# Edges and sort of a graph kernel: softplus halves stacked on 96 partitions, four filter products in two banks, sums ahead of the next filters

### What does this kernel compute?

```python
def ssp(x): return jax.nn.softplus(x) - LOG2          # F = 32, R = 20
s, v = hs[idx_j], hv[idx_j]                            # messages gathered per edge
h = ssp(f_ij @ W1 + b1)                                # E x 32
Wij = (h @ W2 + b2) * rcut_ij[:, None]                 # E x 6*32; four of the six are used
edge = concatenate([t_s1 * Wf[..., 0], t_s2 * Wf[..., 1], t_v1 * Wf[..., 2:3], t_v2 * Wf[..., 3:4], ...])
agg = segment_sum(edge, idx_i, num_segments=n)
```

### What does the change do?

`mag` becomes rows 64 to 95 of `hidden`, rows 33 to 63 are zero, and `w2` has its weights a second time in rows 64 to 95, so that one product of 96 rows takes the place of two of 33 and 32 rows. `psW` has two banks; the bank comes from the look-ups, which now have one. `sums(g)` stands ahead of `filters(g + 1)`. In `setup`, `w2` is cleared by GpSimd and loaded with the edge inputs, and `hidden` is cleared whole at the start of the stage.

```diff
+            nc.gpsimd.memset(W.w2[:], 0.0).then_inc(made, 1)
...
-                     (W.w2[0:F], A.w2), (W.w2[F:F + 1], A.b2.unsqueeze(0)))
...
+                      (W.w2[0:F], A.w2), (W.w2[F:F + 1], A.b2.unsqueeze(0)), (W.w2[2 * F:3 * F], A.w2))
...
-    mag = sb("mag", [F, 2, GROUP * PARTS])
-    hidden = sb("hidden", [F + 1, 2, GROUP * PARTS])
-    half = sb("half", [F, 1])
+    hidden = sb("hidden", [3 * F, 2, GROUP * PARTS])
+    half = sb("half", [3 * F, 1])
...
-    psW = ps("psW", 1, [128, GROUP, 4 * F])[0]
+    psW = ps("psW", 2, [128, GROUP, 4 * F])
...
-    banks = ps("psG", 2, [128, 512])
-    psG = [bank[:, 0:GROUP * COLS].rearrange("p (j c) -> p j c", j=GROUP) for bank in banks]
-    psP = ps("psP", 1, [128, 2 * TILES])[0]
+    looks, places = ps("psG", 1, [128, 512])[0], ps("psP", 1, [128, 512])[0]
+    psG, psP = looks[:, 0:GROUP * COLS].rearrange("p (j c) -> p j c", j=GROUP), places[:, 0:2 * TILES]
...
-                    nc.tensor.matmul(psW[0:PARTS, j], hidden[:, g % 2, cols], W.w2[:, 0:4 * F], start=True, stop=False)
-                    last = nc.tensor.matmul(psW[0:PARTS, j], mag[:, g % 2, cols], W.w2[0:F, 0:4 * F], start=False, stop=True)
+                    last = nc.tensor.matmul(psW[g % 2][0:PARTS, j], hidden[:, g % 2, cols], W.w2[:, 0:4 * F], start=True, stop=True)
...
                     hidden_of(g + 2)
+                sums(g)
                 if g + 1 < GROUPS:
                     filters(g + 1)
-                sums(g)
...
-                small = mag[:, g % 2]
+                small = hidden[2 * F:3 * F, g % 2]
...
-            do(nc.vector.memset(hidden[F:F + 1], 1.0), nc.vector.memset(half[:], 0.5))
+            do(nc.vector.memset(hidden[:], 0.0), nc.vector.memset(half[:], 0.5))
+            do(nc.vector.memset(hidden[F:F + 1], 1.0))
             dve.sem_inc(s["psH_free"], 2)
-            dve.sem_inc(s["psW_free"], 1)
+            dve.sem_inc(s["psW_free"], 2)
             dve.sem_inc(s["hidden_free"], 2)
-            dve.sem_inc(s["psG_free"], 2)
+            dve.sem_inc(s["psG_free"], 1)
```

More of the change, by code:

```diff
@@ L136, in _ @@
             nc.gpsimd.memset(T.dst_ext[:], -1).then_inc(made, 1)
-            pool.wait_ge(made, 1)
-            pool.sem_inc(made, -1)
+            nc.gpsimd.memset(W.w2[:], 0.0).then_inc(made, 1)
+            pool.wait_ge(made, 2)
+            pool.sem_inc(made, -2)
             pool.sem_inc(cleared, 1)
@@ L162, in _ @@
                      (W.in2f[:, 0], A.in2f_s), (W.in2f[:, 1], A.in2f_v), (W.f2o1_s[0:2 * F], A.f2o1_s),
-                     (W.f2o2_s[:], A.f2o2_s), (W.w1[:], A.w1), (W.b1[:], A.b1.rearrange("(f a) -> f a", a=1)),
-                     (W.w2[0:F], A.w2), (W.w2[F:F + 1], A.b2.unsqueeze(0)))
+                     (W.f2o2_s[:], A.f2o2_s), (W.w1[:], A.w1), (W.b1[:], A.b1.rearrange("(f a) -> f a", a=1)))
             for out, in_ in moves:
@@ L171, in _ @@
                       (T.rcut[:], A.rcut.rearrange("(p t) -> p t", t=TILES)),
-                      (T.y[:], A.y.rearrange("(p t) c -> p t c", t=TILES)))
+                      (T.y[:], A.y.rearrange("(p t) c -> p t c", t=TILES)),
+                      (W.w2[0:F], A.w2), (W.w2[F:F + 1], A.b2.unsqueeze(0)), (W.w2[2 * F:3 * F], A.w2))
             for out, in_ in moves2:
@@ L179, in _ @@
         def _(pe):
-            pe.wait_ge(weights_in, 16 * 11)
+            pe.wait_ge(weights_in, 16 * 9)
             nc.tensor.matmul(psV[:], raw_vT[:].rearrange("k a m -> k (a m)"), raw_o2v[:], start=True, stop=True)\
@@ L190, in _ @@
             dve.sem_inc(done, -2)
-            dve.wait_ge(weights_in, 16 * 11)
+            dve.wait_ge(weights_in, 16 * 9)
             root = 1.0 / math.sqrt(B)
@@ L573, in l0_edges @@
     psH = ps("psH", 1, [F, GROUP * PARTS])[0]
-    psW = ps("psW", 1, [128, GROUP, 4 * F])[0]
+    psW = ps("psW", 2, [128, GROUP, 4 * F])
     psR = ps("psR", 2, [128, 2, AGG])
     psT = ps("psT_s", 1, [128, GROUP * PARTS])[0]
-    banks = ps("psG", 2, [128, 512])
-    psG = [bank[:, 0:GROUP * COLS].rearrange("p (j c) -> p j c", j=GROUP) for bank in banks]
-    psP = ps("psP", 1, [128, 2 * TILES])[0]
-    psN, psOff, psH_second = banks[0][0:ROWS, 0:COLS], banks[0][0:ROWS, COLS:COLS + 1], banks[1][0:F, 0:GROUP * PARTS]
+    looks, places = ps("psG", 1, [128, 512])[0], ps("psP", 1, [128, 512])[0]
+    psG, psP = looks[:, 0:GROUP * COLS].rearrange("p (j c) -> p j c", j=GROUP), places[:, 0:2 * TILES]
+    psN, psOff, psH_second = looks[0:ROWS, 0:COLS], looks[0:ROWS, COLS:COLS + 1], places[0:F, 0:GROUP * PARTS]
     done = chip.sem("dve_done")
@@ L701, in look_up @@
                 for j in range(GROUP):
-                    look = nc.tensor.matmul(psG[q % 2][0:PARTS, j], row_T[:, q % 2, j * PARTS:(j + 1) * PARTS],
+                    look = nc.tensor.matmul(psG[0:PARTS, j], row_T[:, q % 2, j * PARTS:(j + 1) * PARTS],
                                             counts[:, q - 1] if q > 0 else first_rank, start=True, stop=True)
@@ L763, in softplus @@
                 finished(1)
-                nc.scalar.activation(small, small, ACT.Ln, bias=half[:, 0:1], scale=0.5).then_inc(s["hidden_ready"], 1)
+                nc.scalar.activation(small, small, ACT.Ln, bias=half[2 * F:3 * F, 0:1], scale=0.5).then_inc(s["hidden_ready"], 1)
             def evacuate(g):
@@ L840, in products @@
                 yv = bcast(T.y[:, tiles, 1:4], F)
-                filt = psW[0:PARTS].rearrange("p j (k f) -> p j k f", k=4)
+                filt = psW[g % 2][0:PARTS].rearrange("p j (k f) -> p j k f", k=4)
                 dve.wait_ge(s["psW_ready"], 1)
@@ L917, in look @@
                     tile = q * GROUP + j
-                    return stt(equal[:, j * COLS:(j + 1) * COLS], psG[q % 2][0:PARTS, j], 1.0, in_column[:, tile], ALU.mult, ALU.mult,
+                    return stt(equal[:, j * COLS:(j + 1) * COLS], psG[0:PARTS, j], 1.0, in_column[:, tile], ALU.mult, ALU.mult,
                                accum_out=rank[:, tile:tile + 1])
@@ L947, in _ @@
             dve.sem_inc(s["rows_ready"], 1)
-            dve.wait_ge(s["psG_free"], 2)
-            dve.sem_inc(s["psG_free"], -2)
+            dve.wait_ge(s["psG_free"], 1)
+            dve.sem_inc(s["psG_free"], -1)
             dve.wait_ge(s["hot_free"], 1)
@@ L955, in _ @@
             dve.sem_inc(s["hidden_free"], -2)
-            dve.wait_ge(s["psW_free"], 1)
-            dve.sem_inc(s["psW_free"], -1)
+            dve.wait_ge(s["psW_free"], 2)
+            dve.sem_inc(s["psW_free"], -2)
             dve.wait_ge(s["edge_free"], 2)
@@ L2600, in program @@
             sb, _ = allocator(edges)
-            W.in2f, W.w1, W.b1, W.w2 = sb("w_in2f", [B, 2, F]), sb("w1", [R, F]), sb("b1", [F, 1]), sb("w2", [F + 1, 6 * F])
+            W.in2f, W.w1, W.b1, W.w2 = sb("w_in2f", [B, 2, F]), sb("w1", [R, F]), sb("b1", [F, 1]), sb("w2", [3 * F, 6 * F])
             T.src_f = sb("src_f", [PARTS, TILES])
```

### What does the profiler show before the change?

One profiled execution on the slowest core, in us unless ns is written; L12 is line 12 of the kernel. 1 busy time (PEld: TensorE's weight loads), 2 busy tenths in 40 slices (PEclk: granted clock), 3 DMA queues, 4 the chain that ended last, 5 costly groups with the idle time before them and its releaser, 6 DMA issues. The chain is left out here.

```text
span 3844.9 us, 56522 instructions
## 1 busy us (share of the span) xinstructions
PE 2936.0 (76%) x12808; PEld 2231.2 (58%) x12808; DVE 1974.7 (51%) x3858; ACT 1547.5 (40%) x2497; POOL 1660.8 (43%) x1341
## 2 busy tenths in 40 slices
PE   3648785677698997993996597989979939966843
PEld 2425564455576775662885455767756628854433
DVE  3635443555221123665664595642246656645988
ACT  3634353677333333331332522433333313335265
POOL 2327764111244224662884063432246628831611
PEclk8656566788799999996998798999989969988965
DMA  6845553676232566882444852336668824457567
GB/s 204 264 168 109 100 108 54 195 218 196 70 93 89 174 183 193 237 237 83 129 130 126 189 178 89 93 95 181 184 197 238 244 68 130 130 140 183 173 205 222
DMA packets 353652, 605.07 MB, mean 157 GB/s; under 512 B 168881, under 2 KB 180534, under 8 KB 336006
## 3 DMA queue, kind: packets, MB, share of 16 engines
q1 hardware_dynamic: 169368, 433.08, 37.7%
q0 software_dynamic: 183488, 165.52, 18.2%
q10 hardware_dynamic: 650, 5.00, 0.4%
HBM read 314.48 MB, written 303.18 MB: 161 GB/s over the span
## 5 line engine op out<-in xcount | busy, mean ns | idle before, releaser
L1592 PE MATMUL psP<-w_high,x_high 128*125 128x512 f32 x1920 | 773.3, 403 | 157.8 <-PEq L1588 155.7
L1592 PE MATMUL psP<-w_high,x_low 128*125 128x512 f32 x1920 | 763.4, 398 | 0.0
L1592 PE MATMUL psP<-w_low,x_high 128*125 128x512 f32 x1920 | 761.6, 397 | 0.0
L1547 DVE TENSOR_TENSOR x_low<-xT,x_high 128x1000 fp32r<-128x1000 f32 (+1 forms) x320 | 300.7, 941 | 782.8 <-DVEq L1545 782.8
L1493 ACT ACTIVATE row<-psP 125x512 f32<-125x512 f32 x480 | 287.4, 599 | 753.4 <-ACTq L1492 753.3
L1592 PEld LDWEIGHTS psP<-w_high,x_high 128*125 128x125 f32 x1920 | 358.9, 187 | 292.8 <-issue 207.1
L1592 PEld LDWEIGHTS psP<-w_high,x_low 128*125 128x125 f32 x1920 | 358.9, 187 | 92.7
L1592 PEld LDWEIGHTS psP<-w_low,x_high 128*125 128x125 f32 x1920 | 359.6, 187 | 85.8
L1539 POOL TENSOR_TENSOR row<-row,bias_row 125x512 f32<-125x512 f32 x160 | 208.5, 1303 | 297.0 <-POOLq L1538 297.0
L1483 ACT ACTIVATE x_high<-xT 128x1000 fp32r (+3 forms) x320 | 266.0, 833 | 159.9 <-ACTq L1478 133.3
L1633 POOL DMA_INDIRECT k_rows<-k,src_i x160 | 231.0, 1444 | 190.1 <-issue 130.9
(11 more groups left out here) (310 smaller groups left out, 5418.3 us busy)
## 6 DMA issues: line engine op xcount, KB each, us to landing
q<-row SPq DMA_DIRECT2D x160, 224.0 KB
k<-row SPq DMA_DIRECT2D x160, 224.0 KB
v<-row SPq DMA_DIRECT2D x160, 224.0 KB
attn_rows<-agg SPq DMA_DIRECT2D x40, 896.0 KB
x_rows<-x_rows SPq DMA_DIRECT2D x80, 448.0 KB
agg_l<-xT SPq DMA_DIRECT2D x40, 448.0 KB
agg<-xT SPq DMA_DIRECT2D x20, 896.0 KB
xin_d<-in_x SPq DMA_DIRECT2D x40, 448.0 KB
```

Source lines behind the costliest of these rows:

```text
L1547: nc.vector.tensor_tensor(x_low[:, b], xs, x_high[:, b], ALU.subtract).then_inc(s["split_ready"], 1)
L1592: last = nc.tensor.matmul(psP[k % 4][0:PARTS], x[:, b, c, j * PARTS:(j + 1) * PARTS], w[:, c], start=n == 0, stop=n == len(parts) - 1)
```

### How long did it take before?

| what | before |
|---|---|
| time, median of 3 runs | 3860.9 us (3853.57 to 3861.99) |
| the profiled execution's own time | 3846.83 us |
| its span | 3844.9 us |
| busy share of the span: PE, DVE, ACT, POOL | 76%, 51%, 40%, 43% |
| scatter-adds of the stage (L980), first and last start | 290.7 and 653.3 us |
| TensorE's granted clock, 370 to 410 us and 530 to 570 us | 0.59 and 0.66 of full speed |

### What was expected?

The prediction took GpSimd to bound the counting groups and a TensorE-VectorE loop the ten ranking groups. It summed 28 us saved, less 5 and 1 us, to 22 us and 3839 us, range 3828 to 3852 us.

### What happened to the run time?

Run time went down by 0.63%.

The changed kernel takes 3832.38 us, the median of four runs (3831.23 to 3839.47); the kernel before, measured four times, takes 3858.68 us (3853.57 to 3861.99). The ratio is 0.9937, with a 95% interval of 0.992 to 0.9954. That is 26 us less, and the interval allows 18 to 31 us.

A forecast was written before the change was run, and what follows sets the result against it.

The forecast's parts named there:

- 28 us from the ranking groups: Edges stage, ten groups where the sort ranks: each was to lose 2.8 us, 28 us in all.
- 5 us for late scatter-adds and low clocks: Taken off the ranking groups' gain, for groups where scatters land late or a lower clock stretches the look-ups.
- A shorter filter step gains next to nothing: Edges stage while the sort counts: GpSimd sets the pace at 16.8 us a group, TensorE and VectorE wait.
- The loop loses half of 5.7 us, 2.85 us: Ranking groups: half the filter products go, but the look-up still stands behind sums and filters; 2.85 us less a group.
- It gets 17.4 us, just above GpSimd's 16.8 us.: Ranking groups: the loop falls from 20.2 to 17.4 us; GpSimd's eight indirect DMAs a group need 16.8 us.
- 1 us for the larger clearings at the start.: Start: larger clearings were to cost 1 us, taken off the gain.
- The one look-up bank costs little: Look-ups in the edges stage: VectorE has read the single bank before the next look-up is due; little cost.
- The way to the other side: Edges stage: 1.2 GHz clock, look-up bank waits and later filters add 3 us in ten groups; 3866 us; slower 0.03.

### Why was the prediction right, and where its sum was not?

The forecast was 3839 us, 22 us less, from ranking groups that lose a stretch of filter products; measured were 3832 us, 26 us less with 18 to 31 us allowed. Direction and range held, and so did the place, as far as the traces tell.

**The main cause.** The stage works through 20 groups of edges; the last ten also rank edges for a sort. Before the change such a ranking group was a loop of TensorE and VectorE: the filters of the next group had one bank and waited until VectorE had read it, and the sums and the look-ups stood behind them. Breaking that loop is what the change brings. It took the ranking groups from 20.4 to 18.3 us, ten of them, 21 us. That it was the loop, and not GpSimd with its gathers and scatter-adds, is shown by leaving out three gathers in four: the old kernel gained 8 us and its ranking groups not a microsecond, the changed kernel went to 60 us under the old one.

**Why 22 us came near 26 us.** In part this was luck. The forecast took 28 us from the ranking groups, less 5 us for late scatter-adds and low clocks and 1 us for clearings. For the ranking groups that makes 23 us, and 21.3 us were measured. But the traces have three terms that the sum had not, or had the other way: the first sums are copied 4.4 us earlier, the ten groups before the ranking take 1.9 us longer, and the work behind the last copy 8.0 us longer. With them the stage ends 15.8 us earlier, not 22 us, and the other 10 us of the medians are placed nowhere.

**"A shorter filter step gains next to nothing"** in the ten groups that count for the sort, ahead of the ranking: this held. Groups 4 to 9 took 18.2 us before and 18.0 us after.

**"The loop loses half of 5.7 us, 2.85 us"**, to 17.4 us a ranking group. The mechanism held, the size did not. In the loop before, TensorE stood idle for 3.4 us ahead of the filters, and what followed ran at the lower clock level, 1.2 GHz: 5.7 us of filters, 3.8 us of sums. In the changed kernel the granted clock between 530 and 570 us is 0.76 where it was 0.66, and in the group shown the four filter products take under 1.1 us and the sums 2.0 us, at 2.4 GHz. So TensorE's part of such a group lost some 4.7 us in filters and 1.8 us in sums, far more than was forecast. How much of it the group as a whole can lose shows where GpSimd has fewer gathers: with three in four left out of both kernels a ranking group took 20.9 us before the change and 16.2 us after it, 4.7 us less. The Trainium skill (TensorE: Matmul & The Clock Gate, "HAM oscillation — how this bites in real kernels") describes a kernel whose products wait for each slice of data and start each slice at the half clock; the old kernel's trace agrees, with a bank in the place of the data. The clearest row for it came with the two banks alone: as many products as before, one of them in 0.48 us instead of 0.78 us, and 3849.6 against 3867.4 us.

**"It gets 17.4 us, just above GpSimd's 16.8 us."** This step failed: GpSimd's pace was misread, and the group stopped at it. The 16.8 us is 40 us divided by the 19 indirect DMAs of the window from 370 to 410 us, times eight. But the window cuts the first and the last of the 19:

```profile
369.04 1.65 POOL L969 DMA_INDIRECT msg<-messages,dst_ext  x1 [0.30 <-issue]
370.99 2.28 POOL L980 DMA_INDIRECT agg_l<-summed,scat_i  x1 [0.30 <-issue]
...
409.39 1.79 POOL L969 DMA_INDIRECT msg<-messages,dst_ext  x1 [0.30 <-issue]
```

From 370.99 to 409.39 us are 17 steps of 2.26 us, so eight take 18.1 us, as the counting groups do. GpSimd's own instructions are 15.6 us of that (four gathers at 1.31 us, four scatter-adds at 2.00 us, the medians of the changed kernel, and 0.30 us after each). The rest is single gathers that last longer and, mostly once a group, a wait of 0.7 to 3.5 us. The sums had then long been copied, so what was waited for is the landing of an earlier scatter-add to the same table (6.2 us in the median, up to 15.0 us in the changed kernel). The shortened loop ran into this pace: 18.3 us, with GpSimd 13 us behind the copies where it had been 2.5 us behind. One group of the ten took 22.6 us, while a zero fill of a table kept the DMA engines 94% busy and messages came late; the other nine steps average 17.8 us. The Trainium skill (DMA: Bandwidth & Descriptors, "Rules for kernel authors") gives the reason for the wait between scatter-adds: an accumulating DMA reads its destination and writes it later with nothing held in between, so another access of the same bytes has to wait for its semaphore. No run here took the wait away.

**"1 us for the larger clearings at the start."** The clearings cost about this: without the larger one (the changed kernel with its halves in two buffers again) the stage's first product starts at 232.73 us, with it at 233.34 us (the 96-row product alone) and 233.88 us (the changed kernel). But the start gained more than that elsewhere, and the first group's sums were copied 4.4 us earlier. At the start too, eight filter products at the low clock stood ahead of the first sums. Fewer products or sums first each give it: the first copy starts at 283.3 us with the 96-row product alone and at 282.7 us with the sums first and two products, but at 288.1 us with the banks alone and at 288.3 us before.

**The end of the stage was not in the sum.** The last copy of sums comes 23.8 us earlier, the end of the stage only 15.8 us. The rest went into the queue of scatter-adds, which before had idled for the sums and now runs behind. From the start of the last copy to the last scatter-add it is 12 us before and 20 us after. GpSimd's last scatter-adds of the changed kernel, alone on the engine and yet 3.5 us apart on average ((637.49 - 623.30) / 4):

```profile
623.30 1.97 POOL L979 DMA_INDIRECT agg_l<-summed,scat_i  x1 [2.42 <-POOLq L989]
626.11 1.98 POOL L979 DMA_INDIRECT agg_l<-summed,scat_i  x1 [0.84 <-issue]
630.55 1.97 POOL L979 DMA_INDIRECT agg_l<-summed,scat_i  x1 [2.46 <-issue]
633.39 1.97 POOL L979 DMA_INDIRECT agg_l<-summed,scat_i  x1 [0.88 <-issue]
637.49 1.98 POOL L979 DMA_INDIRECT agg_l<-summed,scat_i  x1 [2.12 <-DMA agg_l<-summed,scat_i]
```

**"The one look-up bank costs little"** held as far as is shown: with the banks alone, the kernel had the single look-up bank and still gained, 0.9952. Its cost by itself was not measured.

**The way to the other side**, the clock falling as TensorE works less, did not come. The clock rose.

**What the parts do.** They stand in for each other rather than add up. The 96-row product alone gave 0.9945, the two banks alone 0.9952, both without the new order 0.9952, both banks and order with two products 0.9946, all together 0.9937, each uncertain by 0.0016 to 0.002. The order has no gain that can be measured; the stage even ended 4 us sooner without it, in one trace each. It was not tried alone on the old kernel.

**What stays open.** The stage's end moved by 15.8 us in the two traces, the medians by 26.3 us. From the end of this stage to the end of the kernel the old one's trace has 3182 us and the changed one's 3190 us, and the four kernels with one part undone or alone 3195 to 3206 us: what follows the stage varies by more than the difference. Whether the last 10 us are this spread or something behind the stage was not settled.

### What carries over to other kernels?

Where a short burst of small products waits in each turn for a bank, price the wait at its own length and at the clock of all that follows it; a second bank or half the products gave the same here, and together hardly more. Before counting the gain, measure the pace of the next limit from turns that it holds already (here the counting groups, 18 us), from start to start, not by dividing a window by the instructions that reach into it. And ask how much work that limit still has when the last turn ends, because that part of the gain is handed back.

### What did the runs show of the hardware that was not expected?

- The granted clock rose with TensorE as busy as before, and with TensorE less busy: in the window of 490 to 570 us it was 0.68 in the old kernel (64.5 us of products' busy time in 80), 0.74 with two banks and as many products (63.4 us), 0.82 with two banks, eight products and the sums first (67.0 us), and 0.78 in the changed kernel (44.2 us). Each is one trace, and busy time is itself longer at the lower clock. That the place of the idle time counts more than its amount fits these rows, but no run here isolates it.
- A matmul of 96 rows with 125 by 128 outputs took no longer than one of 33 rows: a record of it lasts 270 ns at its shortest, one of 33 rows 269 ns, one of 32 rows 267 ns.
- While SyncE's zero fill ran, from 538 to 553 us of the changed kernel, the DMA engines moved 234 GB/s with a share of 0.94, and VectorE stood 8.8 us for gathered messages. From 270 to 660 us a gather lands 4.4 us after its issue in the median and 13.5 us at most.
